# A transformer block on one Trainium2 core: another order of the work ahead of the first mixture-of-experts FFN

**Profile.** One profiled execution on the slowest core, in us unless ns is written; L12 is line 12 of the kernel. 1 busy time (PEld: TensorE's weight loads), 2 busy tenths in 40 slices (PEclk: granted clock), 3 DMA queues, 4 the chain that ended last, 5 costly groups with the idle time before them and its releaser, 6 DMA issues.

```text
span 489.9 us, 13252 instructions
## 1 busy us (share of the span) xinstructions
PE 421.1 (86%) x3914; PEld 398.8 (81%) x3914; DVE 308.7 (63%) x1177; ACT 336.0 (69%) x975; POOL 308.4 (63%) x359
## 2 busy tenths in 40 slices
PE   2899539979999999936899888774899999999994
PEld 1899539979999999935777666654799999999993
DVE  0646767656666666613798989993586855555551
ACT  0422129848888888715999888842588888888881
POOL 2037777776677766643604178787876777677774
PEclk9999999979999999985899989955799999999998
DMA  8991142163343211119100010101525224431110
GB/s 226 337 241 57 53 126 77 65 166 116 98 109 103 70 48 35 40 29 312 40 1 2 3 42 30 53 25 63 133 77 141 66 86 122 109 89 47 46 42 17
DMA packets 53124, 43.38 MB, mean 89 GB/s; under 512 B 9629, under 2 KB 47778, under 8 KB 52928
## 3 DMA queue, kind: packets, MB, share of 16 engines
q1 hardware_dynamic: 43696, 24.41, 19.1%
q0 software_dynamic: 8640, 17.52, 10.8%
q10 hardware_dynamic: 720, 0.60, 0.5%
HBM read 23.82 MB, written 19.62 MB: 89 GB/s over the span
## 4 chain that ended last, share of the span: by engine, by line
PE 60%; POOL 14%; DMA 11%; issue 6%; DVE 5%; ACT 2%; SPq 1%; ACTq 0%; POOLq 0%; DVEq 0%
PE classes L1158 24%; PE bank L1147 16%; POOL sorted_rows L531 10%; PE classes L1147 8%; DMA sorted_rows<-x_sb,rows 8%; PE bank L1137 3%; PE bank L1093 2%; PE bank L1195 2%; PE classes L1103 2%; DVE probs L981 1%; DVE row_max L979 1%; DMA bqkv_sb<-in_b_qkv 1%; POOL x_sb L488 1%; PE bank L1263 1%; PE classes L1219 1%
## 5 line engine op out<-in xcount | busy, mean ns | idle before, releaser
L531 POOL DMA_INDIRECT sorted_rows<-x_sb,rows x128 | 124.2, 971 | 75.3 <-DVE rows L806 31.2
L1158 PE MATMUL classes<-w_sb,hT 128*128 x1136 | 151.3, 277 | 0.3 <-DVE y_rows L912 0.3
L1158 PEld LDWEIGHTS classes<-w_sb,hT 128*128 128x128 f32 x1136 | 139.4, 194 | 0.6 <-issue 0.6
L568 ACT ACTIVATE hT<-bank,stage_w 128x128 f32<-128x128 f32 x380 | 108.4, 368 | 39.0 <-PE bank L1147 38.9
L1147 PE MATMUL bank<-xT,stage_w 128*128 128x128 f32 x760 | 103.4, 280 | 0.3 <-DVE xT L898 0.3
L1147 PEld LDWEIGHTS bank<-xT,stage_w 128*128 128x128 f32 x760 | 95.7, 198 | 0.6 <-issue 0.6
L586 ACT ACTIVATE stage_w<-w_pack 128x516 f32 x142 | 91.4, 648 | 0.4 <-issue 0.4
L539 POOL DMA_INDIRECT x<-y_rows,tile_rows x71 | 70.3, 990 | 31.5 <-DVE y_rows L920 12.1
L898 DVE COPY xT<-bank 128x128 f32<-128x128 f32 x142 | 41.2, 291 | 75.3 <-PE bank L1137 73.8
L539 POOL DMA_INDIRECT out_x<-y_rows,tile_rows x71 | 70.5, 993 | 28.3 <-DVE y_rows L912 9.7
L568 ACT ACTIVATE hT<-classes,stage_w 128x128 f32<-128x128 f32 x188 | 53.7, 369 | 23.5 <-PE classes L1147 23.0
(11 more groups left out here) (129 smaller groups left out, 525.7 us busy)
## 6 DMA issues: line engine op xcount, KB each, us to landing
tile_rows<-sorted_rows SPq DMA_DIRECT2D x142, 68.0 KB
x_sb<-x SPq DMA_DIRECT2D x16, 268.0 KB, 5.2
x_sb<-in_x SPq DMA_DIRECT2D x16, 256.0 KB, 5.5
w_pack<-in_w SPq DMA_DIRECT2D x1, 2048.0 KB, 9.8
w_sb<-in_w SPq DMA_DIRECT2D x1, 2048.0 KB, 12.3
sorted_rows<-x_sb,rows POOLq DMA_INDIRECT x128
sorted_rows<-filler SPq DMA_DIRECT2D x17, 68.0 KB, 3.1
x<-y_rows,tile_rows POOLq DMA_INDIRECT x71
```

Of the source, the lines that this page charges most:

```text
L531: pool.indirect_dma_start(out=sorted_rows, out_offset=bass.IndirectOffsetOnAxis(ap=rows[k][:, t:t + 1], axis=0), in_=x_sb[:, groups[k][0] ...
L568: last = nc.scalar.activation(hT[:, n % HIDDEN, c, :], bank[n % HIDDEN][:, c * P:(c + 1) * P], ACT.Relu, bias=stage_w[:, n % WEIGHT_SLOTS, ...
L1158: last = nc.tensor.matmul(bank[4 + n % 2][:, 0:D], hT[:, n % HIDDEN, c, :], w2_sb[:, bass.ds(expert[i], 1), c, :], start=(c == 0), stop=(c ...
```

**Timings so far.**

| | before |
|---|---|
| time, median of 3 runs | 491.89 us (491.21 to 495.26) |
| span of the profiled execution | 489.9 us |
| PE busy | 421.1 us (86%) |
| ACT busy | 336.0 us (69%) |
| DVE busy | 308.7 us (63%) |
| POOL busy | 308.4 us (63%) |

**Computes.**

```python
def _L0_ffn_ref(x, gate_w, gate_b, w1, b1, w2, b2):     # E, H, D = 8, 512, 128
    xf = x.reshape(-1, d)                               # 8192 tokens of 128
    logits = xf @ gate_w.T + gate_b
    top1 = jnp.argmax(logits, axis=-1)
    out = jnp.zeros_like(xf)
    for e in range(n_experts):
        h = jax.nn.relu(xf @ w1[e].T + b1[e])
        y = h @ w2[e].T + b2[e]
        out = out + jnp.where((top1 == e)[:, None], y, jnp.zeros((), y.dtype))
    return out.reshape(b, s, d)

x = x + 0.5 * _L0_ffn_ref(_layernorm(x), ...)
x = x + _L0_attn_ref(_layernorm(x), ...)   # 16 heads of 8, segments of 256, stride 4
x = x + 0.5 * _L0_ffn_ref(_layernorm(x), ...)
```

**Patch.** The loads of the gate weights and of the gate's bias have semaphores of their own. TensorE transposes the first chunk as soon as the constants and that chunk are there, then computes the gate's mean; the QKV weights' mean comes behind the gate of chunk 8. VectorE takes the moments of the first chunk, centres the gate, and centres the QKV weights later, ahead of the first list of tiles. ScalarE runs a square root on a small tile between its DMA issues. The deviation of group 0 is computed after chunk 1 instead of chunk 2. The ranks of groups 0, 1 and 2 stand behind the gate of chunks 2, 7 and 13, instead of 4, 9 and 15, and VectorE's moments of the later chunks are dealt out anew between the steps of the groups.

```diff
--- before.py
+++ after.py
@@ -300,10 +300,12 @@
         attended = sb("attended", [P, 2, R * CLASS_HEADS, HEAD_DIM])
 
         consts_loaded, weights_loaded = sem("consts_loaded"), sem("weights_loaded")
+        gate_loaded, gate_b_loaded = sem("gate_loaded"), sem("gate_b_loaded")
         x_loaded = [sem(f"x_loaded{c}") for c in range(CHUNKS)]
         pack_loaded, w2_loaded = sem("pack_loaded"), sem("w2_loaded")
         average_made, eps_made, power_made = sem("average_made"), sem("eps_made"), sem("power_made")
-        means_done, centred = sem("means_done"), sem("centred")
+        gate_mean_done, qkv_means_done = sem("gate_mean_done"), sem("qkv_means_done")
+        gate_centred, centred = sem("gate_centred"), sem("centred")
         gate_rows_loaded, gate_ready = sem("gate_rows_loaded"), sem("gate_ready")
         qk_bias_loaded, k_bias_ready = sem("qk_bias_loaded"), sem("k_bias_ready")
         att_T_done, att_T_copied = sem("att_T_done"), sem("att_T_copied")
@@ -499,6 +501,7 @@
             def scale_logits(k):
 
                 at, n = groups[k][0] * R, groups[k][1] * R
+                pool.wait_ge(gate_b_loaded, 16)
                 pool.wait_ge(logits_taken, phase_no[k] + 1)
                 done(variance(("ffn1", groups[k][0])))
                 own()
@@ -544,8 +547,10 @@
         @block.scalar
         def _(act):
             act.dma_start(cst[:], consts).then_inc(consts_loaded, 16)
-            act.dma_start(gate_sb[:], gate_w).then_inc(weights_loaded, 16)
-            act.dma_start(gate_b_sb[:], gate_b.partition_broadcast(P)).then_inc(weights_loaded, 16)
+            act.dma_start(gate_sb[:], gate_w).then_inc(gate_loaded, 16)
+            act.dma_start(gate_b_sb[:], gate_b.partition_broadcast(P)).then_inc(gate_b_loaded, 16)
+            act.wait_ge(eps_made, 1)
+            nc.scalar.activation(exp_first[:], eps[:], ACT.Sqrt)
             act.dma_start(wqkv_sb[:], w_qkv).then_inc(weights_loaded, 16)
             act.dma_start(bqkv_sb[:], b_qkv.partition_broadcast(P)).then_inc(weights_loaded, 16)
 
@@ -637,11 +642,10 @@
                         part = probs[:, (j + 1) % 2, 2 * s:2 * s + 2, :]
                         nc.scalar.activation(part, part, ACT.Exp, scale=SCALE).then_inc(exp_done, 1)
 
-            act.wait_ge(eps_made, 1)
             for c in range(CHUNKS):
                 copy_chunk("ffn0", c)
-                for g, (at, chunks) in enumerate(groups[0, g] for g in range(LAST + 1)):
-                    if c == min(at + chunks, CHUNKS - 1):
+                for at, chunks in (groups[0, g] for g in range(LAST + 1)):
+                    if c == min(at + chunks - (at == 0), CHUNKS - 1):
                         deviation(("ffn0", at))
             act.wait_ge(pack_loaded, 48)
             experts(0)
@@ -670,14 +674,17 @@
             done(nc.vector.tensor_copy(tri[:], cst[:, C_TRI:C_TRI + P]))
             done(nc.vector.memset(ones[:], 1.0))
 
-            def centre():
-                dve.wait_ge(means_done, 1)
-                nc.vector.tensor_tensor(gate_c[:], gate_sb[:], bank[4][:, 0:E], ALU.subtract).then_inc(centred, 1)
+            def centre_gate():
+                dve.wait_ge(gate_mean_done, 1)
+                nc.vector.tensor_tensor(gate_c[:], gate_sb[:], bank[4][:, 0:E], ALU.subtract).then_inc(gate_centred, 1)
                 done(nc.vector.tensor_copy(gate_mean[:], bank[4][:, 0:E]))
+
+            def centre_qkv():
+                dve.wait_ge(qkv_means_done, 1)
+                dve.wait_ge(gate_centred, 1)
                 nc.vector.tensor_tensor(wqkv_c[:, :, 0:QKV], wqkv_sb[:],
                                         bank[5][:, 0:R * QKV].rearrange("p (r n) -> p r n", r=R),
                                         ALU.subtract).then_inc(centred, 1)
-                dve.wait_ge(centred, 2)
                 nc.vector.tensor_copy(wqkv_c[:, :, QKV:QKVG],
                                       gate_c[:].unsqueeze(1).to_broadcast([P, R, E])).then_inc(centred, 1)
 
@@ -762,6 +769,7 @@
                     dve.sem_inc(logits_taken, 1)
                     yield
                     own()
+                    dve.wait_ge(gate_b_loaded, 16)
                     done(nc.vector.tensor_tensor(logits[:, some], logits[:, some], per_expert(gate_b_sb[:], n), ALU.add))
                     yield
                     own()
@@ -1013,21 +1021,25 @@
                     moments("ffn0", c)
 
             dve.wait_ge(numbered, 2)
-            centre()
-            first_moments(0, 2)
+            first_moments(0, 1)
+            centre_gate()
+            first_moments(1, 2)
             variance(("ffn0", 0))
-            first_moments(2, 4)
+            first_moments(2, 3)
             invert(("ffn0", 0))
             whole(pick((0, 0)))
+            first_moments(3, 4)
+            whole(place_rows((0, 0)))
             first_moments(4, 6)
             variance(("ffn0", 2))
-            whole(place_rows((0, 0)))
+            first_moments(6, 7)
             invert(("ffn0", 2))
             whole(pick((0, 1)))
-            first_moments(6, 9)
+            first_moments(7, 9)
             whole(place_rows((0, 1)))
             first_moments(9, 12)
             variance(("ffn0", 6))
+            centre_qkv()
             whole(list_tiles((0, 1)))
             invert(("ffn0", 6))
             whole(pick((0, 2)))
@@ -1266,27 +1278,30 @@
                     last.then_inc(ctx_done, 1)
 
             pe.wait_ge(consts_loaded, 16)
-            pe.wait_ge(weights_loaded, 64)
+            transpose_chunk("ffn0", 0)
+            pe.wait_ge(gate_loaded, 16)
             pe.wait_ge(average_made, 1)
-            nc.tensor.matmul(bank[4][:, 0:E], average[:], gate_sb[:], start=True, stop=True)
-            nc.tensor.matmul(bank[5][:, 0:R * QKV], average[:], wqkv_sb[:].rearrange("p r n -> p (r n)"), start=True,
-                             stop=True).then_inc(means_done, 1)
-            for c in range(CHUNKS + 1):
+            nc.tensor.matmul(bank[4][:, 0:E], average[:], gate_sb[:], start=True, stop=True).then_inc(gate_mean_done, 1)
+            for c in range(1, CHUNKS + 1):
                 if c < CHUNKS:
                     transpose_chunk("ffn0", c)
                 if c == 1:
-                    pe.wait_ge(centred, 1)
-                if c >= 1:
-                    gate(c - 1)
-                if c == 5:
+                    pe.wait_ge(gate_centred, 1)
+                gate(c - 1)
+                if c == 3:
                     rank((0, 0))
-                if c == 10:
+                if c == 8:
                     rank((0, 1))
-            rank((0, 2))
+                if c == 14:
+                    rank((0, 2))
+                if c == 9:
+                    pe.wait_ge(weights_loaded, 32)
+                    nc.tensor.matmul(bank[5][:, 0:R * QKV], average[:], wqkv_sb[:].rearrange("p r n -> p (r n)"),
+                                     start=True, stop=True).then_inc(qkv_means_done, 1)
             pe.wait_ge(w2_loaded, 16)
             pe.wait_ge(routed, phase_no[0, LAST - 1] + 1)
             experts(0, {RANK_TILE[0]: lambda: rank((0, LAST))})
-            pe.wait_ge(centred, 3)
+            pe.wait_ge(centred, 2)
             pe.wait_ge(blocks_cleared, 2 + 2 * V_SLOTS)
             for j in STEPS:
                 attention_step(j)
```

**Effect.** Change in run time: -1.2%.

The change makes the kernel faster: 485.99 us median of 4 runs (483.10 to 487.87) against 491.55 us for the kernel before beside it, a ratio of 0.9882 with a 95% interval of 0.984 to 0.9924. In a second set of runs the changed kernel took 485.67 us against 492.84 us, ratio 0.9892 (0.9816 to 0.9968). The profiled execution after has a span of 486.0 us (489.9 before); it belongs to a run of 487.87 us, the slowest of the four, so its span shows less than the median.

The account below looks back on a forecast made before the run. GpSimd's 48 early row stores were taken to set the pace until TensorE runs back to back; about -11 us at the first store, mostly lost beside loads, leaves some 5.5 us: likeliest 486.3 us, range 481.5 to 490.5.

Parts of the forecast that it names:

- First store near 17.6 us, 11 us earlier: Ahead of the first FFN: GpSimd's first row store moves from 28.6 us to near 17.6, terms summing to about -11.
- Waiting no longer for the weight loads, the QKV mean and the table load: Ahead of the first store: weight-load wait about -3.3 us, QKV mean's matmuls -1.5, table load -1.3, partly hidden.
- The earlier ranks: Ahead of the first store: first group's ranks two chunks earlier, each 1.51 us of gate matmuls and about 0.95 transposes, -4.9.
- Most of that isn't kept, because stores land slowly beside the loads: Row stores until about 34 us: landing takes 6.7 us, three under way at most, leaving a lead of 5 to 7.
- 8 or 9 stores: GpSimd's row stores from 17.6 to 35 us, against two or three issued by then before and the ninth at 41.84.
- First tiles and second batch move together by some 5.5 us: First FFN: the first tiles and the second batch both come some 5.5 us earlier.
- Nothing behind gives it back: After the second batch reaches TensorE, busy back to back: the lead of some 5.5 us is kept to the end.
- The rival that the prediction named: Second batch: 48th store gains nothing, TensorE idles longer, slow first outputs cost 2 to 3 us; 494 us, no separate chance.

**Why the prediction was right, and where its account was too simple.**

The main cause of the measured gain (485.99 us against 491.55, ratio 0.9882) is the earlier start of GpSimd's row stores. With all of the change in place and only the first store held back to 27.76 us, near its old 28.61, the kernel took 491.46 us, a ratio of 1.0003 (0.9975 to 1.0031) to the kernel before. The prediction named that cause, and 486.3 us. That it came within 0.3 us is in part luck: the four runs of the changed kernel lie between 483.10 and 487.87 us, and one step of the account, below, was too simple.

Its steps, one by one:

- "First store near 17.6 us, 11 us earlier" (of the rows that GpSimd stores for the first FFN) was right: 18.08 us in the trace, 10.5 earlier. The terms were about right as well. Waiting no longer for the weight loads, the QKV mean and the table load was put at 6.1 us together; the first gate matmul moved from 14.61 to 9.00 us, 5.6. TensorE started before the 6.2 us that were expected, at 4.45 us with the first chunk, but the transposes of the second chunk stand ahead of the first gate, and that chunk landed at 8.04 us. The earlier ranks were put at 4.9 us; putting them back moved the first store by 4.4 us.
- "Most of that isn't kept, because stores land slowly beside the loads" was right, and was the step that carried the size. The prediction expected 8 or 9 stores by 35 us; the trace has 9, the ninth 7.0 us earlier than before (5.5 in a second trace), and in the chain of waits stores of that time take 6.45, 6.74 and 6.12 us to land, against 2.27 us once the loads are through. With 3.5 MB of the 4 MB of w1 and w2 left out the changed kernel took 478.04 us, while the kernel before, with the same left out, took 490.31 us against 492.84: late stores hardly met the loads, early ones do. In these two kernels the lead of 11.3 us at the first store was still 11.2 us at the 48th, where with all loads 10.5 us became 6.2. Without those loads the change would be worth about 10.7 us (good to about 3 us), twice what it is.
- On what lies behind such a landing, the Trainium skill's page "DMA: Bandwidth & Descriptors" (Queues, rings and completion order) says that each DMA engine takes turns between the queues that have work for it; the trace agrees in direction, with a store of one queue taking 6.5 us beside another queue's loads and 2.3 us without, though no run here shows the turns themselves. The same page (Anatomy of one DMA) puts a DMA issued from GpSimd at about 2.0 us plus its bytes at 436 GB/s, by which 128 rows of 544 bytes are an estimated 2.2 us; the trace has 2.27 once the loads are through.
- "First tiles and second batch move together by some 5.5 us" was right: the 24th store, the last that the first tiles need, came 5.3 us earlier, the 48th, the last for the second batch of tiles, 6.2, and the second batch reached TensorE 6.5 us earlier.
- "Nothing behind gives it back" was too simple. The prediction took TensorE, busy back to back from the second batch on, as what ends FFN 0. GpSimd is as tight there: its 71 output stores start only when its row stores are through and took 97 to 101 us in every trace. In the first trace of the change TensorE's last output came 9.3 us earlier and GpSimd's last output store 7.1 us earlier (209.0 instead of 216.1 us); with the earlier ranks alone put on the kernel before, 6.6 and 3.1 us earlier. Attention follows that store by 7.2 to 7.6 us in every trace. In these two traces the last store follows the last output by 5.6 and 6.9 us, so GpSimd's stores ended the stage; in the six others by 3.4 to 3.7 us, where the two engines end about together. One of the six is a second trace of the change: TensorE's outputs ended 2.2 us later, behind a slow clock at the second batch, and the last store still came at 209.0 us.
- In the first trace the whole ended only 3.9 us earlier, 3.4 us less than attention's start gained. From attention's start to the end the traces of these kernels span 266.2 to 269.8 us, with no order by kernel, so one execution can't show where a few us go; the medians do.

The rival that the prediction named, that the 48th store would not follow, so that TensorE idles longer and starts the second batch slowly (494 us), didn't come: it followed by 6.2 us. A better granted clock at the second batch isn't the cause either. In the seven us behind the first output of the second batch it was 0.58 before, 1.00 in the first trace of the change and 0.76 in its second, and the two runs of the change agree (485.99 and 485.67 us); the kernel with its first store held back had the quick first outputs too (1.15 us) and no gain.

What the two halves of the change are worth is less clear. With the earlier ranks taken out again the kernel took 485.62 us (ratio 0.9895), as fast as the whole change; with the ranks alone on the kernel before it took 488.60 us (0.9957, 0.9926 to 0.9988). So the early start of the gate is enough for all of the gain that can be measured, and the earlier ranks gain little by themselves and nothing visible on top: the 4.4 us by which they bring the first store forward fall into the time of the loads, 1.4 us of them reach the 48th store, and the output stores even that out in the traces. The intervals are some 0.5% wide on either side, so up to 2.5 us either way stay open here, and why the earlier ranks alone gave no more than 0.4% while their 48th store came 4.4 us earlier wasn't settled: with the ranks put back in the changed kernel the 48th store stands within 0.4 us of theirs (88.40 and 88.76 us), so the start of the stores doesn't tell these two apart. The trace with the earlier ranks alone, that of the slowest of ten runs, shows GpSimd's output stores behind TensorE at the end, and not what held them.

**What to carry to other kernels.**

Before costing an earlier start, look at what the newly started transfers will run beside: here 10.5 us at the first store became 6.2 us at the 48th, because stores that land in 2.3 us take 6.5 us beside the weight loads, and at three under way that is the pace; with most of those loads left out 11.3 us stayed 11.2. An engine that issues one transfer after another in two stages (here 64 row stores, then 71 output stores) carries its start time through both, so it can end a stage in which TensorE looks like the limit; the last store, not the last matmul, is what to compare. Test a start-time theory by holding that start back alone: one wait took the whole gain away.

**What the runs showed of the hardware.**

- An indirect store of 128 rows costs GpSimd 0.96 us (the first 1.15) and 0.30 us until the next, 1.26 us each, beside loads as without them; the landing of the store three ahead stretches this, to 2.1 us a store beside loads (first to ninth, 18.08 to 34.86 us).
- ScalarE's table load took 1.28 us wherever it stood, as the Trainium skill has it ("ScalarE: Activation LUTs", What ACT_TABLE_LOAD costs: about 1283 ns). With a square root as the first function no second load came with the copies that followed: the two loads of the kernel before the first FFN (12.57 and 18.05 us) became one at 2.17 us.
- The granted clock that a trace records doesn't by itself give TensorE's speed in the gate stage. With the earlier ranks alone on the kernel before it fell from 1.00 to 0.50 (1.2 of 2.4 GHz) between 16 and 18 us, while TensorE was busy without a gap, and stayed there through the stage; in the kernel before it is recorded as 1.00 there. Yet in both the matmuls of one chunk followed those of the last by 2.45 us (23.39 and 25.84 us; 21.21 and 23.66 us). Only ahead of the fall did two chunks' transposes follow one another faster, by 1.29 us (15.49 and 16.78 us). The pace of the matmuls has to be read beside the recorded clock.
